# One core, early-fusion transformer block: rstd moved between the last scatters, padding stored by SyncE, first weights fetched ahead

### What is the reference?

```python
h = _L0_tok_ref(x, W, b, pos)                    # 196 patch rows per image
h = jnp.concatenate([h, txt], axis=1)            # (128, 273, 192)
h = h + _L0_attn_ref(_layernorm(h), theta, W_combine)
z = _layernorm(h)
idx = jnp.argmax(softmax(z @ router_w + router_b), axis=-1)   # 4 experts
y = gelu(z @ w1[idx] + b1[idx], exact) @ w2[idx] + b2[idx]
h = h + y + z
```

### What was edited?

In the periods 63 to 65 of POOL, the rstd2 of the next pair stands between the two scatters of a pair; before, it stood ahead of the next pair's first scatter, behind the second one of this pair. The padding rows are no longer scattered by POOL with eight indirect transfers through a table of row numbers: SP reads each region's end and stores 256 contiguous rows there, four stores in all, and stores the fifth, fixed block ahead of them. SP fetches the weights of the first two tiles as soon as the table stands, before it waits for padding and scatters; the rows of these tiles, and all of the other tiles, follow after the wait. The table of padding row numbers and its constant go.

```diff
--- before.py
+++ after.py
@@ -72,6 +72,10 @@
             "choose:-4 com0:-2 com1:-2 qbT:2 attnT:-1 qaT:2 qa:3 ln2:-2 com1:-1 rank:-4 norm:0 angle:4 com0:-1").split()
 POOL_ORDER = ("rstd2:-4 rstd1:4 scatter:-4 scatter:-3").split()
 SP_ORDER = ("vrest:0 loadA:4 tscore:0 texts:4 vrest:1 loadB:4").split()
+
+POOL_TAIL = {B // 2 - 1: "rstd2:-4 rstd1:4 scatter:-4 rstd2:-2 scatter:-3".split(),
+             B // 2: "scatter:-4 rstd2:-2 scatter:-3".split(),
+             B // 2 + 1: "scatter:-4 scatter:-3".split()}
 JOBS = ("patchA", "patchB", "norm", "attnT", "qaT", "qbT", "com0", "com1", "rank")
 JOB_OF = {"patch0": "patchA", "patch2": "patchB"}
 
@@ -301,8 +305,7 @@
         place = sb("place", [128, SLOTS, NT], i32)
 
         pad_rows = sb("pad_rows", [128, ROW])
-        pad_lane = sb("pad_lane", [128, TJ])
-        pad_place = sb("pad_place", [128, TJ, NE], i32)
+        region_end = sb("region_end", [1, NE], i32)
         tile_no = sb("tile_no", [1, TILES])
         tile_row = sb("tile_row", [1, TILES])
         tile_expert = sb("tile_expert", [1, TILES])
@@ -364,7 +367,7 @@
         dve_chain, pool_chain = sem("dve_chain"), sem("pool_chain")
 
         N_CONST_DMAS = 6
-        N_MADE = 58
+        N_MADE = 57
         N_CLEARED = 8
 
         block = ctx.enter_context(nc.Block())
@@ -441,22 +444,40 @@
             do = {"loadA": load_a, "loadB": load_b, "texts": load_texts, "vrest": move_values, "tscore": move_scores}
             run_periods(sp, SP_ORDER, lambda step, img, p: do[step](img))
 
-            sp.wait_ge(tiles_ready, 1)
-            sp.wait_ge(pads_stored, 16 * (TJ * NE + 1))
-            for s in range(SLOTS):
-                sp.wait_ge(scattered[s], 16 * NT * (B // SLOTS))
+            sp.wait_ge(consts_made, N_MADE)
+            sp.dma_start(sorted_rows[NE * CAP:NE * CAP + TB, :].rearrange("(p j) r -> p j r", j=TJ),
+                         pad_rows[:, None, :].to_broadcast([128, TJ, ROW])).then_inc(pads_stored, 16)
+            sp.wait_ge(pads_ready, 1)
+            for e in range(NE):
+                end = sp.value_load(region_end[0:1, e:e + 1], min_val=e * CAP, max_val=e * CAP + B * T)
+                sp.dma_start(sorted_rows[bass.ds(end, TB), :].rearrange("(p j) r -> p j r", j=TJ),
+                             pad_rows[:, None, :].to_broadcast([128, TJ, ROW])).then_inc(pads_stored, 16)
+
+            def at_tile(tile):
+                col = tile.index()
+                return (sp.value_load(tile_at[0:1, 0, bass.ds(col, 1)], min_val=0, max_val=NE * CAP),
+                        sp.value_load(tile_at[0:1, 1, bass.ds(col, 1)], min_val=0, max_val=NE - 1))
+
+            def fetch_weights(k, expert):
+                sp.dma_start(w_sb[0:WP, k], experts[bass.ds(expert, 1)].rearrange("e p c -> (e p) c")).then_inc(rows_in[k], 16)
 
             def fetch(tile):
                 k = tile.slot
+                early = tile.reg is None and tile.base == 0
+                if early and k == 0:
+                    sp.wait_ge(tiles_ready, 1)
+                    for slot in range(2):
+                        fetch_weights(slot, at_tile(Tile(0, None, slot))[1])
+                    sp.wait_ge(pads_stored, 16 * (NE + 1))
+                    for s in range(SLOTS):
+                        sp.wait_ge(scattered[s], 16 * NT * (B // SLOTS))
                 if tile.past(SLOTS_B):
                     sp.wait_ge(rows_out[k], tile.in_slot(16 * TJ))
-                col = tile.index()
-                row = sp.value_load(tile_at[0:1, 0, bass.ds(col, 1)], min_val=0, max_val=NE * CAP)
-                expert = sp.value_load(tile_at[0:1, 1, bass.ds(col, 1)], min_val=0, max_val=NE - 1)
+                row, expert = at_tile(tile)
                 sp.dma_start(in_sb[:, k], sorted_rows[bass.ds(row, TB), :].rearrange(
                     "(p j) r -> p j r", j=TJ)).then_inc(rows_in[k], 16)
-                sp.dma_start(w_sb[0:WP, k], experts[bass.ds(expert, 1)].rearrange(
-                    "e p c -> (e p) c")).then_inc(rows_in[k], 16)
+                if not early or k >= 2:
+                    fetch_weights(k, expert)
 
             run_tiles(sp, ["fetch"], {"fetch": fetch})
             for k in range(SLOTS_B):
@@ -493,8 +514,6 @@
             for e in range(NE):
                 make(pool.memset(region[:, e:e + 1], float(e * CAP)))
             make(pool.iota(pad_rows[:, TOK_AT:TOK_AT + 1].bitcast(i32), [[0, 1]], base=NOWHERE, channel_multiplier=0))
-            make(pool.iota(pad_lane[:], [[128, TJ]], base=0, channel_multiplier=1,
-                           allow_small_or_imprecise_dtypes=True))
             make(pool.iota(tile_no[:], [[1, TILES]], base=0, channel_multiplier=0,
                            allow_small_or_imprecise_dtypes=True))
             pool.wait_ge(cleared, N_CLEARED)
@@ -552,15 +571,8 @@
                                             rows[0:n, s, t, :], None).then_inc(scattered[s], 16)
 
             do = {"rstd1": rstd_1, "rstd2": rstd_2, "scatter": scatter}
-            all_periods(POOL_ORDER, lambda step, img, p: do[step](img))
-
-            pool.dma_start(sorted_rows[NE * CAP:NE * CAP + TB, :].rearrange("(p j) r -> p j r", j=TJ),
-                           pad_rows[:, None, :].to_broadcast([128, TJ, ROW])).then_inc(pads_stored, 16)
-            pool.wait_ge(pads_ready, 1)
-            for e in range(NE):
-                for k in range(TJ):
-                    pool.indirect_dma_start(sorted_rows, bass.IndirectOffsetOnAxis(pad_place[:, k, e:e + 1], 0),
-                                            pad_rows[:], None).then_inc(pads_stored, 16)
+            for p in range(FIRST, LAST + 1):
+                do_period(p, None, POOL_TAIL.get(p, POOL_ORDER), lambda step, img, p: do[step](img))
 
             def give_back(tile):
                 k = tile.slot
@@ -870,9 +882,7 @@
             all_periods(DVE_ORDER, step_of)
 
             dve.wait_ge(read["rank"], B // 2)
-            for e in range(NE):
-                ins = dve.tensor_scalar(pad_place[:, :, e], pad_lane[:], region[:, e:e + 1], None, ALU.add)
-            ins.then_inc(pads_ready, 1)
+            dve.tensor_copy(region_end[:], region[0:1, :]).then_inc(pads_ready, 1)
             for e in range(NE):
                 ins = dve.tensor_scalar(full[:, e:e + 1], region[0:1, e:e + 1], float(TB - 1 - e * CAP), 1 / TB, ALU.add, ALU.mult)
             link(ins)
```

### Where does the old version spend its time?

One profiled execution on the slowest core, in us unless ns is written; L12 is line 12 of the kernel. 1 busy time (PEld: TensorE's weight loads), 2 busy tenths in 40 slices (PEclk: granted clock), 3 DMA queues, 4 the chain that ended last, 5 costly groups with the idle time before them and its releaser, 6 DMA issues.

```text
span 2253.8 us, 62677 instructions
## 1 busy us (share of the span) xinstructions
PE 2152.9 (96%) x21772; PEld 1516.3 (67%) x21772; DVE 1691.4 (75%) x5811; ACT 1391.5 (62%) x2394; POOL 1009.1 (45%) x1448
## 2 busy tenths in 40 slices
PE   5899999999999999999999999999981999999997
PEld 5566666666666666666666666666641788888886
DVE  4688888888888888888888888888863666666664
ACT  0677777777777777777777777777770222222221
POOL 1024434344344444344343443444435466666665
PEclk9899999999999999999999999999995899999999
DMA  3222222222222222222322222222201676676664
GB/s 118 74 60 74 75 88 71 68 75 80 84 70 71 76 76 85 69 72 75 88 73 68 74 81 82 71 69 77 78 18 42 209 220 212 212 220 210 215 213 133
DMA packets 165605, 232.40 MB, mean 103 GB/s; under 512 B 70368, under 2 KB 115357, under 8 KB 165360
## 3 DMA queue, kind: packets, MB, share of 16 engines
q1 hardware_dynamic: 130992, 173.11, 26.4%
q0 software_dynamic: 34368, 55.99, 7.5%
HBM read 171.65 MB, written 56.91 MB: 101 GB/s over the span
## 4 chain that ended last, share of the span: by engine, by line
PE 72%; issue 12%; POOL 12%; DVE 1%; ACT 1%; DMA 0%; POOLq 0%; SPq 0%; DVEq 0%
PE job_bank L978 18%; PE pv_bank L1046 17%; PE pair_ps L1028 12%; POOL out L570 9%; PE job_bank L1070 7%; PE job_bank L1003 6%; PE pv_bank L1040 3%; PE pair_ps L1020 3%; PE job_bank L1054 2%; PE job_bank L1063 2%; POOL gate L568 1%; PE job_bank L991 1%; POOL sorted_rows L551 1%; PE pair_ps L954 0%; ACT probs L602 0%
## 5 line engine op out<-in xcount | busy, mean ns | idle before, releaser
L602 ACT ACTIVATE probs<-pair_ps 128x546 f32<-128x546 f32 x1536 | 878.3, 625 | 313.5 <-PE pair_ps L1028 298.5
L551 POOL DMA_INDIRECT sorted_rows<-rows,place x384 | 404.9, 1054 | 125.7 <-issue 125.7
L978 PE MATMUL job_bank<-w_patch_sb,x_sb 128*128 128x196 f32 x2304 | 430.4, 337 | 9.9 <-DVE h L696 6.2
L1046 PE MATMUL pv_bank<-probs,w_sb 128*32 128x273 f32 x6144 | 432.7, 399 | 0.2 <-ACT probs L602 0.2
L978 PEld LDWEIGHTS job_bank<-w_patch_sb,x_sb 128*128 128x128 f32 x2304 | 381.6, 192 | 24.3 <-issue 18.0
L623 ACT ACTIVATE hidden<-pair_ps,w_sb 96x256 f32<-96x256 f32 x280 | 116.4, 465 | 426.3 <-PE pair_ps L1130 426.3
L1028 PE MATMUL pair_ps<-qb_T,qa_T 32*128 32x273 f16 x3072 | 326.1, 282 | 6.6 <-ACT probs L602 5.4
L570 POOL DMA_INDIRECT out<-o_sb,in_sb x280 | 278.9, 996 | 112.3 <-issue 112.3
L1028 PEld LDWEIGHTS pair_ps<-qb_T,qa_T 32*128 32x128 f16 x3072 | 106.0, 92 | 247.8 <-ACT probs L602 105.7
L1046 PEld LDWEIGHTS pv_bank<-probs,w_sb 128*32 128x32 f32 x6144 | 174.3, 110 | 143.2 <-issue 15.8
L1130 PE MATMUL pair_ps<-turned,w_sb 96*96 96x256 f32 x1120 | 267.2, 381 | 0.0
(11 more groups left out here) (153 smaller groups left out, 3196.8 us busy)
## 6 DMA issues: line engine op xcount, KB each, us to landing
x_sb<-pieces SPq DMA_DIRECT2D x192, 384.0 KB, 3.4
w_sb<-experts SPq DMA_DIRECT2D x140, 336.9 KB, 3.4
in_sb<-sorted_rows SPq DMA_DIRECT2D x140, 200.0 KB, 2.6
txt_T_sb<-txt_T SPq DMA_DIRECT2D x64, 115.5 KB, 2.1
h<-txt SPq DMA_DIRECT2D x128, 48.0 KB
v_rest<-w_sb SPq DMA_DIRECT2D x384, 2.1 KB
sorted_rows<-rows,place POOLq DMA_INDIRECT x384
out<-o_sb,in_sb POOLq DMA_INDIRECT x280, 3.0
```

The source lines that it names most:

```text
L551: pool.indirect_dma_start(sorted_rows, bass.IndirectOffsetOnAxis(place[0:n, s, t:t + 1], 0), rows[0:n, s, t, :], None).then_inc(scattered[ ...
L602: act.activation(out_, src, ACT.Exp, scale=DK ** -0.5).then_inc(exp_done, 1)
L978: ins = pe.matmul(bank[:, at:at + E4], x_sb[:, q % X_SLOTS, k], w_patch_sb[:, k, :], start=k == 0, stop=k == KP - 1)
L1046: ins = pe.matmul(pv_bank[32 * c:32 * c + 32, 0:T], values[:, at:at + 32], probs[:, half, c, t, :], start=False, stop=j == NG - 1 and t == 1)
```

### What were the times without the change?

| | |
|---|---|
| median of 3 runs | 2257.13 us (2256.78 to 2257.65) |
| profiled execution | 2255.59 us, span 2253.8 us |
| busy share of the span | PE 96%, PEld 67%, DVE 75%, ACT 62%, POOL 45% |
| last matmul-heavy stretch of phase one ends | about 1710 us of the span |
| PE busy, 1710 to 1740 us | 0.33 us of 30 |
| PE busy, 1760 to 1800 us | 40.00 us of 40 |
| mean granted TensorE clock, 1710 to 1740 us | 0.50 |

### What was expected?

The prediction took GpSimd's serial chain up to the first fetch, with TensorE idle, to set the end; phase two merely starts earlier. Savings of 11.0 + 6.2 + 1.0 = 18.2 us gave 2239.0 us, range 2236.0 to 2243.5 us.

### Faster or slower?

The edit saved 0.76% of the run time.

The changed kernel took 2239.79 us (median of 4 runs, 2238.75 to 2241.48) against 2256.95 us (median of 4, 2256.73 to 2257.65) before. The ratio is 0.9924 with a 95% interval of 0.9907 to 0.9941: 17.2 us less.

A forecast was written before the change was run, and what follows sets the result against it.

The forecast's parts named there:

- Padding: Between the phases: with SyncE storing the padding rows during the last scatters, the first fetch follows the last scatter, 11.0 us off.
- Order of the rstd: GpSimd's last pairs: with rstd ahead of image 123's scatter, the last pair's gate comes at about 1716.4, not 1722.61, 6.2 us off.
- Weights: Start of phase two: the first tile no longer waits for its weights after its rows are issued, an estimated 1.0 us off.
- TensorE's clock: Gap and start of phase two: clock low in the gap either way, assumed to rise as long after the first tile as before.
- The slower side: SyncE's register reads and four stores take over 30 us behind the last place, fetch slips past 1745.54: about 2262 us; chance 0.01.

### Why the forecast held, and which step of it missed

**Main cause.** The change shortens the stretch between the two phases, in which TensorE is idle and a serial chain on GpSimd decides when the rows of the first tile can be fetched. GpSimd opens each image's scatters with a gate, a small instruction that waits for the image's row numbers. From a common point of this chain (the gate of image 122) to TensorE's first transpose of phase two it took 57.3 us before and 40.7 us after, 16.6 us less, of a measured 17.2 us (2256.95 to 2239.79 us). Most of it is the padding: eight indirect issues and one direct one kept GpSimd busy from 1731.52 to 1742.50 us, 11.0 us behind the last scatter. SyncE's four contiguous stores take 5.18 us from the start of the first issue to the end of the last, and run beside the scatters. With the old order of GpSimd kept and only padding and weights changed, the first transpose came 11.0 us earlier than before (46.3 against 57.3 us), and the kernel took 2244.3 us instead of 2256.8.

**Padding, forecast 11.0 us: held.** It was the whole issue time. Two kernels with the new order and without weights ahead differ in the padding alone: the first transpose came at 52.4 us with GpSimd's padding and at 40.5 us with SyncE's. Of these 11.9 us, 1.1 us was there when the last scatter issue ended, which leaves 10.8 us for the padding. The Trainium skill ("DMA: Bandwidth & Descriptors", section "Issuing engines are not separate DMA queues") says that issuing from several engines at once saves only the issuing time, which is usually small beside the transfer. The first half agrees with this trace. The second does not carry over to this chain: in the trace before, a padding issue came every 1.27 us and landed 2.4 us after its start, so that eight in a row on one engine took 10 us, about four times the 2.4 us of one.

**Order of the rstd, forecast 6.2 us: held for the end of the scatters (6.3 us), by two errors that cancel.** The forecast put the gate of image 124 at 13.1 us after that of image 122 (1705.8 against 1692.66), since VectorE may write a row slot only after image 123's scatter has landed. It took this landing to be at 1704.5 us, which no row gave. The slot did hold VectorE, but the landing came about 0.45 us later than that, 2.9 us after the last issue began, and the gate stood at 13.6 us. After that the gate of the last pair (images 126 and 127) came at 24.3 us, where 23.7 had been forecast (1716.4). The last scatter issue ended 6.3 us earlier than before, because the whole 8.9 us of the last pair, forecast unchanged, was 8.3 us in the kernels in which its gate did not wait. That the total came out is luck. Undoing the order alone cost 5.6 us to the first transpose and 4.5 us of the median; adding it alone to the kernel before gave 4.9 and 5.5 us. By these runs it is worth 4.5 to 5.6 us of the kernel's time.

**Weights, forecast 1.0 us off: missed.** This is the step that failed. The first tile did start 2.4 us after its rows were fetched instead of 3.6. But the fetch itself slipped from 3.0 us to 4.85 us behind the last issue of GpSimd. The forecast carried the 3.0 us over unchanged. The two weight fetches, 674 KB issued from 1726.0 to 1728.0 us, were in flight with the last scatter, and the DMA engines were 83% busy from 1728 to 1730 us. The last packets of GpSimd's own queue ran between 3.0 and 3.5 us behind the end of its last issue. In the changed kernel with each tile's weights fetched behind its rows again, the last packets ran within 1.5 us of that point, the rows left after 3.2 us, and the first transpose came at 40.5 us, as good as with them (40.7): 1.65 us of delay against 1.5 us saved (the first tile starts 3.95 us behind its fetch there, 2.4 with the weights ahead). So fetching the weights ahead gained nothing where 1.0 us had been forecast. With the same bytes moved ahead of the padding stores, both came out well: GpSimd's packets done within 1.5 us, rows after 3.2 us, first tile 2.5 us later, first transpose at 39.6 us. So the loss is the collision and not a longer landing of the scatter by itself or the padding stores. That transfers started by different engines run on the same 16 DMA engines and interleave, as the Trainium skill has it ("DMA: Bandwidth & Descriptors", section "Issuing engines are not separate DMA queues"), agrees with these three kernels.

**TensorE's clock, forecast unchanged: held for the change.** The granted clock fell to 0.50 (1.2 GHz) about 8.5 us after the gate of image 122 in both kernels (at 1701 and 1704 us), when TensorE had only short groups of matmuls left, and stayed there through the gap. It rose to 1.00 (2.4 GHz) about 9 us after the first transpose in both. From the first transpose to the end there were 503.8 and 503.4 us. Without the weights ahead it was 503.8 us, again with 9 us. In the other three kernels (old order restored, new order alone, weights ahead of the padding) it was 502.4 to 502.7 us, with the full clock back after about 7 us; so some 1 us of these three profiled executions is not the edit's.

**The slower side.** It would have needed over 30 us of register reads and stores on SyncE behind the last row numbers. The four stores with their reads took 6.2 us from the last row numbers (1718.15) to the end of the last issue (1724.4), well inside the scatters.

**The sum.** Forecast 11.0 + 6.2 + 1.0 = 18.2 us. In the profiles it is 11.0 for padding, 6.3 for order, 1.2 for the tile's shorter wait for its data, less 1.8 for the later fetch: 16.6 us with rounding. With the 0.4 us of phase two it is 17.0, and the medians show 17.2. The total came within 1.0 us of the forecast because the term that failed was a small one.

### What carries over to other kernels?

When two phases meet, list what the first transfer of the second phase waits for, and take off the engine that ends last everything that another engine can do in contiguous pieces; its issue time there was the gain here, in full. A prefetch into such a gap that is in flight with the transfer that the gap waits for can cost what it saves, as it did here: issue it earlier, or leave it. Where run-to-run variation is as large as the terms in question, measure in each profile from a point that the change cannot move.

### What was not expected of the hardware?

The landing of image 123's indirect scatter, from the start of its last issue to VectorE's step behind it, took 2.91, 2.92, 3.35 and 3.98 us in four kernels with the same work at this point. In the two longer cases a transfer of instructions (1 packet, 0.02 MB) ran on the DMA engines meanwhile, 1.25 to 1.75 us after that issue had begun, and in the two shorter ones none did; that it is the cause was not tested. And the part of phase one ahead of image 122's scatters, with the same work in every kernel, ended between 1688.4 and 1698.8 us in the profiled executions, a spread of 10.4 us and more than any term but the padding. TensorE came back to full clock 7 to 9 us after its first transpose of phase two, with the same matmuls in each case. For these two no cause was found.
